# Value matmuls in two blocks of sixteen a turn, with VectorE's small operations placed beside them

### Which function is being tuned?

```python
x = x + 0.5 * ffn(layernorm(x))          # 8 experts, top 2, silu(h @ Wg) * (h @ Wi) @ Wo
# attention, x is (4, 512, 128), 16 heads of 8
qkv = layernorm(x) @ Wqkv.T + bqkv
scores = einsum('bhsd,bhtd->bhst', q, k) / sqrt(8)
vals = einsum('bhst,bhtd->bhsd', softmax(scores), v)
x = x + vals.reshape(B, S, D) @ Wo.T + bo
x = x + 0.5 * ffn(layernorm(x))
```

### Which lines change?

The four calls of `values` in a turn, each alone behind the scores of one step (`k` = 6, 7, 0, 1), become two pairs: both calls of the first half at `k` = 7, both of the second half at `k` = 1. The value projection `v` goes from `k` = 6 to 7. On VectorE the reciprocals go from `u` = 0, the statistics and moments from `u` = 4 and 5, all to `u` = 3; the value add goes from `u` = 14 to 15. On GpSimd the combine goes ahead of the normalisation.

```diff
@@ GpSimd, turn
+                if ok(c + 4):
+                    combined(it, c + 4)
                 if ok(c - 2):
                     normalise(it, c - 2)
                 if ok(c + 4):
-                    combined(it, c + 4)
                     rest(it, c + 4)
@@ VectorE, turn
-                    if u == 0 and ok(c - 2):
+                    if u == 3 and ok(c + 4):
+                        stats(it, c + 4)
+                    if u == 3 and ok(c - 2):
                         reciprocals(it, c - 2)
-                    if ok(c + 4):
-                        if u == 4:
-                            stats(it, c + 4)
-                        if u == 5:
-                            moments(it, c + 4)
+                    if u == 3 and ok(c + 4):
+                        moments(it, c + 4)
                     if u == 7 and ok(c + 3):
                         qk_lo(it, c + 3)
                     if u == 8 and ok(c - 2):
                         project(it, c - 2)
-                    if u == 14 and ok(c + 3):
+                    if u == 15 and ok(c + 3):
                         v_add(it, c + 3)
@@ TensorE, turn
-                    if k < 2 and ok(c - 1):
-                        values(it, c - 1, 1, k)
+                    if k == 1 and ok(c - 1):
+                        values(it, c - 1, 1, 0)
+                        values(it, c - 1, 1, 1)
                     if k == 2 and ok(c + 3):
                         qk(it, c + 3)
                     if k == 3 and ok(c - 2):
                         project(it, c - 2)
-                    if k == 6 and ok(c + 3):
+                    if k == 7 and ok(c + 3):
                         v(it, c + 3)
-                    if k >= 6 and ok(c):
-                        values(it, c, 0, k - 6)
+                    if k == 7 and ok(c):
+                        values(it, c, 0, 0)
+                        values(it, c, 0, 1)
```

### What did one profiled run look like?

One profiled execution on the slowest core, in us unless ns is written; L12 is line 12 of the kernel. 1 busy time (PEld: TensorE's weight loads), 2 busy tenths in 40 slices (PEclk: granted clock), 3 DMA queues, 4 the chain that ended last, 5 costly groups with the idle time before them and its releaser, 6 DMA issues.

```text
span 580.4 us, 10911 instructions
## 1 busy us (share of the span) xinstructions
PE 513.2 (88%) x3434; PEld 347.2 (60%) x3434; DVE 341.8 (59%) x747; ACT 352.1 (61%) x640; POOL 256.8 (44%) x419
## 2 busy tenths in 40 slices
PE   6758999999997999999999999998785999999970
PEld 5327888878784444444444444443443788888860
DVE  5783333457455788888888888882167333333335
ACT  2635555544556887777777777779621655555530
POOL 4944767665645333333333332003012466666630
PEclk8767999999998999999999999999966999999995
DMA  8670111524232344444444444411220111111206
GB/s 301 201 219 23 47 55 42 129 50 110 57 86 52 98 113 111 112 113 114 108 105 111 115 115 106 106 32 31 66 60 14 33 51 46 46 47 47 86 30 181
DMA packets 107574, 51.80 MB, mean 89 GB/s; under 512 B 72768, under 2 KB 94656, under 8 KB 107520
## 3 DMA queue, kind: packets, MB, share of 16 engines
q1 hardware_dynamic: 99424, 39.42, 26.0%
q0 software_dynamic: 4992, 10.23, 5.7%
q10 hardware_dynamic: 3104, 1.45, 0.9%
HBM read 30.63 MB, written 20.32 MB: 88 GB/s over the span
## 4 chain that ended last, share of the span: by engine, by line
PE 62%; DVE 19%; DMA 7%; issue 5%; POOL 3%; ACT 2%; ACTq 0%; DVEq 0%; SPq 0%; POOLq 0%
PE PVB L1276 10%; PE ST L1212 10%; PE S L1246 9%; DVE mx L1053 8%; PE ST L1194 6%; PE ST L1196 5%; PE ST L1195 5%; PE ST L1261 5%; PE ST L1203 5%; DMA big<-x_tok,idx 3%; DMA x_sb<-in_x 2%; POOL y_tok L519 2%; DVE hot_r L932 2%; PE PVB L1189 2%; PE ST L1097 1%
## 5 line engine op out<-in xcount | busy, mean ns | idle before, releaser
L1053 DVE TENSOR_REDUCE mx<-S 128x1 f32<-128x512 f32 x256 | 170.2, 682 | 37.7 <-PE S L1246 35.8
L739 ACT ACTIVATE big<-ST 128x1024 f32<-128x1024 f32 x128 | 129.4, 1026 | 45.5 <-PE ST L1261 35.0
L1246 PE MATMUL S<-stack,qz 128*128 128x512 f32 x256 | 112.5, 447 | 10.5 <-DVE mx L1053 9.8
L519 POOL DMA_INDIRECT y_tok<-big,idx x78 | 77.0, 988 | 67.2 <-ACT big L703 63.5
L513 POOL DMA_INDIRECT big<-x_tok,idx x78 | 79.3, 1017 | 42.9 <-issue 22.1
L1246 PEld LDWEIGHTS S<-stack,qz 128*128 128x128 f32 x256 | 48.1, 189 | 83.8 <-issue 39.8
L982 DVE TENSOR_TENSOR big<-ST,big 128x512 f32<-128x512 f32 x78 | 53.9, 691 | 62.6 <-PE ST L1196 58.1
L1261 PE MATMUL ST<-stack,kz 128*128 128x512 f32 x256 | 84.7, 413 | 2.7 <-ACT big L739 1.8
L1212 PE MATMUL ST<-w_exp,turned 128*128 x624 | 82.8, 276 | 1.2 <-ACT big L703 1.1
L697 ACT ACTIVATE turned<-ST 128x512 f32<-128x512 f32 x78 | 46.6, 597 | 51.9 <-PE ST L1203 50.8
L1212 PEld LDWEIGHTS ST<-w_exp,turned 128*128 128x128 f32 x624 | 75.8, 192 | 2.0 <-issue 2.0
(11 more groups left out here) (152 smaller groups left out, 594.2 us busy)
## 6 DMA issues: line engine op xcount, KB each, us to landing
stack<-qk_hop SPq DMA_DIRECT2D x16, 512.0 KB, 4.2
qk_hop<-qk_hl SPq DMA_DIRECT2D x96, 64.0 KB
big<-in_w_gate_up SPq DMA_DIRECT2D x4, 1024.0 KB, 12.0
att_hop<-o_sb SPq DMA_DIRECT2D x16, 256.0 KB, 2.0
qz<-qk_hop SPq DMA_DIRECT2D x64, 48.0 KB
x_tok<-xn_v SPq DMA_DIRECT2D x8, 256.0 KB, 2.3
w_exp<-in_w_down SPq DMA_DIRECT2D x8, 256.0 KB, 4.6
yg<-y_tok SPq DMA_DIRECT2D x16, 128.0 KB
```

The source lines that it names most:

```text
L519: pool.indirect_dma_start(y_tok, bass.IndirectOffsetOnAxis(ap=idx[:, j, 1:2], axis=0), y_out[:, j % 2, :], None).then_inc(q.stored[j % 2], 16)
L739: act.activation(prob[:, cp, b, :, :].rearrange("p c s -> p (c s)"), ST[k % 2][:, :], ACT.Exp, scale=HD ** -0.5).then_inc(a_exp, 1)
L1053: dve.tensor_reduce(mx[:, c % 2, u:u + 1], SB[u % 2][:, :], X, ALU.max).then_inc(a_max, 1)
L1246: pe.matmul(SB[u % 2][:, :], qz[:, b, P * ch:P * (ch + 1)], k_st(r), start=True, stop=True).then_inc(a_s, 1)
```

### How fast was the old version?

| | before |
|---|---|
| median of 3 runs | 580.72 us (578.01 to 580.93) |
| profiled execution, its own time | 582.47 us, span 580.4 us |
| PE busy | 513.2 us (88%) |
| DVE (VectorE) busy | 341.8 us (59%) |
| ACT (ScalarE) busy | 352.1 us (61%) |
| POOL (GpSimd) busy | 256.8 us (44%) |
| mean granted TensorE clock, share of full speed | 0.944 |
| row maxima, L1053 | 256 of 682 ns |
| exponentials, L739 | 128 of 1026 ns |
| value matmuls, L1276 | 512 records, 68.0 us together |

### What happened to the run time?

Run time stayed within half a per cent, up by 0.34%.

The changed kernel takes 582.63 us (median of 20 runs) against 580.56 us for the kernel before (20 runs): a ratio of 1.0034, 95% interval 1.0018 to 1.005. It is slower by about 2 us.

The account below looks back on a forecast made before the run. No single engine was taken to bound an attention turn (14.84 us); sums gave about 14.3 by VectorE, 14.7 by ScalarE. Expected 14.6, a quarter microsecond less in some 16 turns, 4 us in all: 576.5 us, range 567 to 585.

Parts of the forecast that it names:

- A quarter of a microsecond less in each of some 16 turns: Attention stage: each turn falls from 14.84 us to an expected 14.6, 4 us in all.
- The steady turn reckoned at 14.3 by VectorE: New attention turn summed along VectorE: maxima, scores, value projection and two value blocks of 1.9 us, about 14.3 us.
- ten maxima with the low parts and projection 6.7: First term of VectorE's sum for the new attention turn: 6.7 us.
- two maxima and a score 1.8: Term of VectorE's sum for the new turn, between the two value blocks: 1.8 us.
- the blocks: Two value blocks in VectorE's sum for the new attention turn, reckoned at 1.9 us each.
- the removed exits and statistics: Attention turn: two of four block entries and exits go, 0.2 us each; statistics, moments, reciprocals (some 1.3) move beside a block.
- ScalarE's way, 14.7: Attention turn: third exponential's start to sixth's end takes 6.34 us, then the eighth score pair; with both blocks about 14.7.
- The forecast of 14.6: Expected length in us of the new attention turn, the rest of the saving being lost to the wait for ScalarE.
- The slower side, statistics that wait for late expert rows: Attention: late expert rows at GpSimd's combine make VectorE wait half a microsecond a turn, 588 us; slower had chance 0.22.

### Why was the prediction wrong?

**The outcome and its main cause.** The forecast was 4 us less (576.5); measured were 2 us more (582.63 against 580.56). The thirteen turns between tile 1 and tile 14 came out even (193.10 us against 193.06), so nothing was gained in the middle. The main cause of the loss is the end of attention: from tile 14's first exponential to tile 15's it took 15.38 us instead of 13.2. TensorE, left without a value block between the last score pairs, idled 1.78 us, its granted clock fell from 1.00 to 0.50, and the block of sixteen took 3.23 us instead of 1.92. With the value calls of the last turns alone put back one by one, the step took 13.01 us and the kernel 0.9998 of the time before. With seven matmuls without use one step ahead of that wait (and four in the next turn), the clock stayed, the block took 1.92 and the step 13.75: about 1.6 of the 2.2 us are the clock's, and 0.55 are left for the block's place. In its profiled execution the first turn lost another 1.06 us.

The clock's fall is likely in the changed kernel, not certain. With shorter row maxima and the last turns as changed, TensorE waited the same 1.78 us and the clock held. Every run lists a mean granted clock, in which the other stages have a part too. It was 0.941 or less in 15 of 20 runs of the changed kernel, and in 6 of 10 with only the first turn's statistics put back. It was so low in only 4 of 29 runs of the kernel before (those taken beside the experiments), in 2 of 12 with the last value calls put back and in 2 of 10 with the matmuls without use.

**"A quarter of a microsecond less in each of some 16 turns".** This is the step that failed, twice. The turns are not sixteen of a kind: the first waits for the last expert rows, and in the last two the row-maximum scores run out that keep TensorE at work (after step 3 of turn 14). There the value blocks were the only filler between score pairs that await ScalarE, and bunching them took the filler away. And the steady turn gained nothing.

**The steady turn reckoned at 14.3 by VectorE.** It is 14.89. The terms as written add up to 14.2; this chain of one turn shows which were too small:

```profile
326.59 0.11 PE MISC L1295
...
327.16 0.71 PE S L1246 x2
...
328.33 0.34 PE S L1246
...
331.00 2.06 DVE mx L1054 x3
...
336.27 1.34 DVE mx L1054 x2
```

One term mis-sized is "ten maxima with the low parts and projection 6.7". From the first maximum at 331.00 the ninth ends at 337.61, and the tenth would end about 0.6 later: 7.2 us. The sum took 0.605 for each maximum, from a pair of 1.21 in the trace before. After the change pairs of 1.34 to 1.37 are common: with two banks a score can be made only when the maximum two before it has ended, and the next maximum starts as that score comes. The other is "two maxima and a score 1.8" between the two blocks, which came to 2.09 (326.59 to 328.68), all of it TensorE's own work in the chain: a transpose, two score pairs and three scores for maxima. These two, 0.5 and 0.3, account for the 0.7 between the terms and the measurement; the blocks were a little shorter than reckoned. So the removed exits and statistics did leave the chain, and the maxima took their time: 41.0% of it, from 24.8%.

**ScalarE's way, 14.7.** This sum was sound. With maxima half as long the turn is 14.56 and hangs on ScalarE's sixth exponential. With ScalarE relieved of 0.63 us instead, it stays at 14.88; with both it is 14.04. VectorE is the first bound and ScalarE stands 0.3 behind it. A saving on TensorE alone could not be worth more than this allowed, and taking the statistics out of VectorE's row was spent again in its slower maxima. The forecast of 14.6 was also below this sum: by 14.7 the same reckoning gives some 2 us less for the kernel, not 4.

**The slower side, statistics that wait for late expert rows.** This was to cost half a microsecond a turn. In the steady turns it did not happen: the combine ended at 328.83, and the statistics ran at 329.32 without waiting.

```profile
328.37 0.46 POOL L564 TENSOR_TENSOR x_sb<-x_sb,yg 128x128 f32<-128x128 f32 x1
329.32 0.28 DVE L1012 BATCH_NORM_STATS2 st<-x_sb 128x6 f32<-128x128 f32 x1
```

In the first turn they did wait, in both kernels (3.29 us before, 3.98 after). With them put back there alone, the stretch behind them was 0.63 of the 1.06 us shorter, in one execution. The wait that was feared is real for one turn, not for all, and was the smaller part; that standing earlier costs time there is likely, its size is not shown.

**What stays open.** The rest of the first turn's loss, and how much of it lies in the executions: the same first turn took 12.24, 12.23 and 12.85 us in three of them. The parts in the traces (1.06 and 2.2, less about 0.3 in the remainder of attention) add to about 3 us, where the timed difference is 2 with an interval from 1 to 2.9. An average over executions in which the clock does not always fall would lie below the profiled one; this would fit, but was not measured.

### What carries over to other kernels?

When work is regrouped in a software pipeline, reckon the first and last turns by themselves: what is surplus work in a steady turn may be the only filler in the last one. Before counting a saving on one engine, reckon the other engines' loops with their buffers (here two banks: maximum plus score for every two), not with the shortest spacing seen; two bounds 0.3 us apart leave little to gain until both move.

### What did the runs show of the hardware?

TensorE's granted clock fell to 1.2 GHz in the last turns without a long pause: in the 11 us before (386 to 397), TensorE was busy 8.39 us and its longest wait was 1.78 us. Before the change it was busy 9.47 us of the 11 us that lie alike to tile 14's first exponential (386.85 to 397.85), and the clock stayed at 2.4 GHz. Neither the idle gap nor this busy time tells by itself. With the same wait of 1.78 us and 8.29 us busy, the kernel with shorter maxima kept 2.4 GHz, and its block took 1.92 us. With a wait of 1.11 us ahead of the block, it took 1.92 us in one kernel and 3.52 at half clock in another. The Trainium skill (TensorE: Matmul & The Clock Gate, "What's actually happening") says of the rise at a kernel's start that the same kernel runs 6, 11 or 14 matmuls at the lower clock in different runs. For a fall in mid-kernel no run here shows this directly, since no kernel was profiled twice; the unlike outcomes of like last turns would fit.

The row maximum of 512 columns has a record of about 0.69 us, but started 0.60 after the one before it when its score was there and about 0.69 when the score came late. A sum that takes the shorter spacing for granted is off by up to about 14% of VectorE's largest item.
